# Graph network of four layers on one core: the last 46 steps of three gather passes, placed among the stage that follows

## The chip, the core and the metric

One core of a Trainium2 chip runs the whole program. Its engines work side by side, each from a queue of its own in program order: TensorE (matmuls), VectorE, ScalarE, GpSimd (which also issues the gathers) and SyncE (which issues the other DMAs). The metric is the device time of one execution in microseconds, the median over runs.

## What is computed

`x` has 6250 nodes of 256 features; 100000 edges are sorted by destination. Four layers, each as `x = layernorm(x + layer(x))`:

```
layer 0: graph attention with 8 heads over the edges (softmax by destination)
layer 1: h = relu(layer_norm(segment_sum(norm * (x W1)[src], dst) + b1) * gamma1 + beta1)    # 256 -> 512
         g = relu(layer_norm(segment_sum(norm * (h W2)[src], dst) + b2) * gamma2 + beta2)    # 512 -> 256
layer 2: relu(segment_sum(edge_weight * (x W)[src], dst) + b)
layer 3: two directed products of 64 features, mixed by edge attributes, softmax with 4 heads
```

In layer 1 every node also has an edge to itself, and `norm` is one over the root of both degrees. Since a segment sum commutes with a product from the right, layer 1 and layer 2 are computed as sum over edges first, dense product afterwards where that is cheaper.

## The kernel before

All is float32. Nodes stand in 49 tiles of 128 rows (`NODE_TILES`), edges in 782 chunks of 128 (`CHUNKS`). A *step* is a pair of a chunk and a node tile that the chunk touches; there are at most 782 + 48 = 830 (`STEPS`).

A *pass* (class `EdgePass`) sums rows over edges, and there are three: pass 1 (plain, table `tab_x1`) and pass 2 (plain, `tab_h2`) in layer 1, pass 3 (weighted, `tab_x2`) in layer 2. For each chunk GpSimd gathers 128 rows into one of 60 slots (L1103). For each step a 128x128 one-hot matrix of destinations is made, on ScalarE by an absolute difference and a relu over four steps (L1111, L1116) or, with weights, on VectorE (L1136), eight steps ahead; TensorE multiplies it by the chunk's rows into one of eight PSUM banks (L1130); VectorE adds the bank to the sums of the step's node tile, whose number it has in a register (L1152). Each add waits for the one before. From step 782 on nothing is gathered any more.

Behind each pass stands a stage, which begins when the pass's last add is done (`pass1_over`, `pass2_over`):

- After pass 1 (`close1_*`), for each tile: turn on TensorE (two transposes, L138), copy from PSUM on ScalarE (`keep`, L146), product with `w1` (four matmuls of 512 columns, L153), then on VectorE scale and bias (L1242), statistics (L1245, L1247), reciprocal of ScalarE's root (L1228), normalisation, gamma, beta (L1230 to L1235); relu on ScalarE (L1212), turn and product with `w2` (class `Dense` again), a last scale on ScalarE (L1206). SyncE stores lots of seven tiles to `tab_h2`, and when all are stored, pass 2 gathers.
- After pass 2 (`close2_*`), in lots of seven tiles: degree product on ScalarE (L1326), bias on GpSimd (L1369), a layer norm (class `Norm`: statistics L183, L187, root L194, reciprocal L199, offset L201, scale L208), gamma on VectorE (L1347), beta on GpSimd (L1364), residual on VectorE (L1342), a second norm, a store to `tab_x2`; GpSimd clears the sums for pass 3 (L1360).
- After pass 3 (`close3_*`), for each tile: a dense product, bias and residual on VectorE (L1432, L1434), a norm, a second dense product, a copy into the table of layer 3 (L1422) and a store.

The order on each engine is written out by hand: one loop of rounds per engine, in which an operation on tile `i - lag` stands at its place. A `Dense` has two banks for turned tiles and two for products. What an engine must not pass is a semaphore wait in its queue, for instance

```
            for i in range(NODE_TILES + 7):
                ...
                if inside(i - 2, NODE_TILES):
                    dense1.multiply(e, i - 2, taken1)
                if inside(i, NODE_TILES):
                    dense1.turn(e, i)
```

## Time and profile before

| | us |
|---|---|
| median of 3 runs | 6114.12 (6110.04 to 6130.61) |
| the profiled execution | 6070.19 |
| its span | 6068.4 |

| engine | busy us | share |
|---|---|---|
| TensorE, matmuls (PE) | 4599.5 | 76% |
| TensorE, weight loads (PEld, beside them) | 2506.9 | 41% |
| VectorE (DVE) | 3513.2 | 58% |
| ScalarE (ACT) | 2591.3 | 43% |
| GpSimd (POOL) | 4037.9 | 67% |

The page gives shares over the whole span; the chain is the work that ended last, followed back from the last instruction, and there the matmul of the passes (L1130) has 39%. The three passes run from 1360 to 2373, from 2593 to 3608 and from 3730 to 4746 us. The granted clock of TensorE is given as a share of full speed: 1.00 is 2.4 GHz, 0.50 is 1.2 GHz. Engines are called by the profile's names in the rows. "Idle before" is the time in which an engine did nothing ahead of an instruction, with what released it.

### The profile page before, as it was taken

The numbers are of one execution on the slowest core, as the hardware profiler recorded it, in microseconds if no ns is written. First come the engines' busy times: TensorE is split into PE (matmuls) and PEld (weight loads), VectorE is DVE, ScalarE is ACT, GpSimd is POOL, SyncE is SP. The second block draws the span as 40 slices with busy tenths as digits, with TensorE's granted clock in tenths as the row PEclk, the third lists the DMA queues.
The fourth block names the chain that finished last, engine by engine and source line by source line (L and its number), as shares of the span: only waits on it lengthen the run. The fifth ranks groups of instructions, "written<-read, shape, count | busy, mean of one in ns | idle before, by whom it ended". The sixth has DMA issues, their size and how long they took to land.

```text
span 6068.4 us, 70752 instructions
## 1 busy us (share of the span) xinstructions
PE 4599.5 (76%) x13320; PEld 2506.9 (41%) x13320; DVE 3513.2 (58%) x10769; ACT 2591.3 (43%) x7522; POOL 4037.9 (67%) x4116
## 2 busy tenths in 40 slices
PE   5888888838888888978888863888888856666663
PEld 3666666623333334633333331333333623333331
DVE  4677777873333335833333347555555767777777
ACT  1555555644444444444444452000000456666664
POOL 2777777727777773067777755777777177777772
PEclk8788788866666668966666565665666977777776
DMA  4334334333333331033333312333333122222221
GB/s 129 106 106 107 102 98 107 105 102 109 106 105 105 106 105 50 31 107 106 105 106 106 105 58 85 105 106 105 105 105 105 35 54 53 54 53 53 53 53 55
DMA packets 237655, 539.07 MB, mean 89 GB/s; under 512 B 68266, under 2 KB 120424, under 8 KB 237242
## 3 DMA queue, kind: packets, MB, share of 16 engines
q0 software_dynamic: 180176, 481.36, 29.0%
q1 hardware_dynamic: 57066, 53.19, 2.7%
q8 instruction: 140, 2.29, 0.2%
q14 instruction: 273, 2.24, 0.1%
HBM read 498.15 MB, written 36.14 MB: 88 GB/s over the span
## 4 chain that ended last, share of the span: by engine, by line
PE 63%; issue 14%; DVE 12%; ACT 5%; POOL 2%; DMA 1%; DVEq 1%; ACTq 0%; POOLq 0%
PE bank L1130 39%; PE bank L1526 10%; PE bank L957 7%; PE bank L814 4%; PE bank L802 2%; DVE reg_acc L1152 1%; DVE scratch L183 1%; DVE scratch L201 1%; DVE reg_acc L985 1%; ACT scratch L1541 1%; POOL scratch L1103 1%; POOL reg_x L710 1%; DVE scratch L1242 1%; DVE reg_x L994 1%; ACT scratch L1546 1%
## 5 line engine op out<-in xcount | busy, mean ns | idle before, releaser
L1130 PE MATMUL bank<-scratch 128*128 x4980 | 2544.7, 626 | 707.9 <-issue 313.0
L1152 DVE TENSOR_TENSOR reg_acc<-reg_acc,bank 128x256 f32 x2490 | 1049.5, 422 | 1803.1 <-PE bank L1130 1779.5
L1130 PEld LDWEIGHTS bank<-scratch 128*128 128x128 f32 x4980 | 1136.6, 278 | 2115.8 <-issue 2089.1
L1103 POOL DMA_INDIRECT scratch<-tab_x,src_idx x1564 | 1479.9, 946 | 514.0 <-issue 360.7
L1111 ACT ACTIVATE scratch<-iota_row,dst_loc 128x128 f32<-128x128 f32 x1660 | 660.7, 401 | 1086.1 <-PE bank L1130 1067.4
L1103 POOL DMA_INDIRECT scratch<-tab_h,src_idx x782 | 739.4, 946 | 494.3 <-DMA tab_h<-reg_acc 256.4
L1499 POOL DMA_INDIRECT scratch<-tab_h,src_idx x832 | 853.8, 1026 | 263.8 <-issue 158.2
L1526 PE MATMUL bank<-scratch 128*128 128x260 f32 x1664 | 676.4, 524 | 424.1 <-issue 402.7
L710 POOL DMA_INDIRECT reg_x<-tab_h,src_idx x832 | 810.8, 975 | 280.8 <-issue 178.8
L957 PE MATMUL bank<-reg_x,scratch 128*128 128x265 f32 x1664 | 630.7, 487 | 105.5 <-DVE reg_x L994 62.7
L1526 PEld LDWEIGHTS bank<-scratch 128*128 128x128 f32 x1664 | 326.4, 242 | 741.1 <-issue 702.3
L146 ACT COPY scratch<-bank 128x256 f32<-128x256 f32 (+1 forms) x196 | 76.6, 415 | 1035.0 <-PE bank L138 1035.0
L985 DVE TENSOR_TENSOR reg_acc<-reg_acc,bank 128x265 f32 x832 | 355.0, 427 | 102.5 <-PE bank L957 87.5
L957 PEld LDWEIGHTS bank<-reg_x,scratch 128*128 128x128 f32 x1664 | 309.0, 222 | 251.2 <-DVE reg_x L994 222.7
L994 DVE TENSOR_TENSOR reg_x<-reg_x 128x256 f32<-128x256 f32 x832 | 349.9, 421 | 0.4 <-ACT reg_x L767 0.4
L1639 DVE TENSOR_TENSOR reg_acc<-reg_acc,bank 128x260 f32 x832 | 341.2, 410 | 9.4 <-DVE reg_acc L1633 7.7
L1651 DVE TENSOR_TENSOR scratch<-scratch 128x256 f32<-128x256 f32 x832 | 342.7, 412 | 0.0
L1541 ACT ACTIVATE scratch<-iota_row,dst_loc 128x128 f32<-128x128 f32 x832 | 320.4, 386 | 0.0
L1136 DVE TENSOR_SCALAR scratch<-iota_row,dst_loc,edge_w 128x128 f32<-128x128 f32 x830 | 293.5, 354 | 0.0
L1564 ACT COPY scratch<-scratch 128x4 f32<-128x4 f32 x832 | 152.5, 183 | 323.7 <-PE bank L1526 318.5
L1552 ACT ACTIVATE scratch<-scratch,attr 128x64 f32<-128x64 f32 x832 | 285.9, 344 | 1.0 <-issue 0.9
L725 ACT ACTIVATE scratch<-iota_row,dst_loc 128x128 f32<-128x128 f32 x832 | 280.8, 391 | 0.0
(229 smaller groups left out, 4399.5 us busy)
## 6 DMA issues: line engine op xcount, KB each, us to landing
scratch<-tab_h,src_idx POOLq DMA_INDIRECT x1614, 2.7
scratch<-tab_x,src_idx POOLq DMA_INDIRECT x1564, 2.7
...
```

Source lines behind the costliest of these rows:

```text
L710: e.indirect_dma_start(rows0[:, t % (3 * S), 0:ROW0], None, tab_h0, bass.IndirectOffsetOnAxis(ap=src_idx[:, t:t + 1], axis=0)).then_inc(*g ...
L957: e.matmul(psum[i % BANKS0][:, 0:W0_ROW], hots0[:, i % (2 * S), :], rows0[:, i % (3 * S), :], start=True, stop=True).then_inc(*product0.up)
L985: e.tensor_tensor(v, v, psum[i % BANKS0][:, 0:W0_ROW], ALU.add).then_inc(*added0.up)
L994: e.tensor_tensor(v, v, bcast(row[:, FEAT:ROW0], 2, [P, H, D]), ALU.mult).then_inc(*weighted0.up)
L1103: e.indirect_dma_start(ring_rows[:, j % SLOTS, :], None, self.table, bass.IndirectOffsetOnAxis(ap=src_idx[:, j:j + 1], axis=0)).then_inc(* ...
L1111: e.activation(ring_hots[:, i % HOTS, :], iota_row[:, :], ACT.Abs, scale=-1.0, bias=dst_loc[:, i:i + 1]).then_inc(*self.far.up)
L1130: e.matmul(psum[i % EDGE_BANKS][:, 0:FEAT], ring_hots[:, i % HOTS, :], slot_rows(e, i), start=True, stop=True).then_inc(*self.product.up)
L1152: e.tensor_tensor(v, v, psum[i % EDGE_BANKS][:, 0:FEAT], ALU.add).then_inc(*self.added.up)
L1499: e.indirect_dma_start(rows3[:, t % (3 * GROUP), :], None, tab_h3, bass.IndirectOffsetOnAxis(ap=src_idx[:, t:t + 1], axis=0)).then_inc(*go ...
L1526: e.matmul(psum[i % BANKS][:, 0:WIDE3], hots3[:, i % 12, :], scaled3[:, i % 4, :], start=True, stop=True).then_inc(*product3.up)
L1541: e.activation(hots3[:, i % 12, :], iota_row[:, :], ACT.Abs, scale=-1.0, bias=dst_loc[:, i:i + 1]).then_inc(*far3.up)
L1651: e.tensor_tensor(scaled3[:, s, 0:FEAT].rearrange("p (h d) -> p h d", h=HEADS3), bcast(message[:, s, :], 1, [P, HEADS3, OUT3]), bcast(weig ...
```

## The change

The last 46 steps of each pass (from step `BODY` = 784 on) leave the pass. They are placed in the rounds of the stage behind it: two steps a round after passes 1 and 3, four after pass 2. Tile `i` (after pass 2: lot `i`) of the stage waits for the adds of the steps of round `i`, and from the round in which no steps are left, for the last add. These steps use two PSUM banks, 6 and 7; each `Dense` has one bank for turned tiles instead of two. The lags between the operations of a stage become shorter, so that there are fewer rounds. The stage after pass 2 goes in lots of four (the last has one tile), with gamma on GpSimd; its weights for the last layer are made at the end of VectorE's rounds. All three stages store lots of four. The buffers move to slots that the last steps do not read. The pass itself runs to step 783 as before.

```diff
+BODY = CHUNKS // GROUP * GROUP + GROUP
...
+TAIL_BANK = 6
+LOTS4 = [(a, min(a + 4, NODE_TILES)) for a in range(0, NODE_TILES, 4)]
...
+    def turn_bank(self, j):
+        return self.turn_banks[j % len(self.turn_banks)]
     def turn(self, e, j):
...
+        if j >= len(self.turn_banks):
+            e.wait_ge(*self.kept(j - len(self.turn_banks)))
         for k in range(self.k_chunks):
...
+            t = e.transpose(self.turn_bank(j)[:, k * P:(k + 1) * P], self.source(j)[:, k * P:(k + 1) * P],
                             self.ident[:, :])
         t.then_inc(*self.turned.up)
...
+            def bank(self, i):
+                return psum[TAIL_BANK + i % 2 if i >= BODY else i % EDGE_BANKS][:, 0:FEAT]
+            def tail(self, n, per):
+                return range(min(BODY + n * per, STEPS), min(BODY + (n + 1) * per, STEPS))
+            def tiles_done(self, n, per):
+                return self.added(self.tail(n, per)[-1] if self.tail(n, per) else STEPS - 1)
...
+                    if i >= BODY:
+                        e.wait_ge(*self.added(i - 2))
+                    elif i >= EDGE_BANKS:
                         e.wait_ge(*self.added(i - EDGE_BANKS))
...
+                    e.matmul(self.bank(i), ring_hots[:, i % HOTS, :], slot_rows(e, i),
                              start=True, stop=True).then_inc(*self.product.up)
...
+            def vector(self, e, steps):
+                for i in steps:
+                    if self.weighted:
+                        self.weighted_hots(e, range(i + HOTS_EARLY, min(i + HOTS_EARLY + 1, STEPS)))
                     if i % GROUP == 0:
                         load_tiles(e, "vector", i)
                     e.wait_ge(*self.product(i))
                     if i:
                         e.wait_ge(*self.added(i - 1))
                     v = sums_of(e, i, 0, FEAT)
...
+                    e.tensor_tensor(v, v, self.bank(i), ALU.add).then_inc(*self.added.up)
...
+        dense1 = Dense((s_turned, s_kept, s_product), lambda j: sums[:, j, :], 2, w1, HIDDEN,
+                       free[:, 3 * HIDDEN:4 * HIDDEN], psum[0:1], psum[1:3], ident)
+        dense2 = Dense((s_turned2, s_kept2, s_product2), lambda j: hid[:, j % 3, :], 4, w2, FEAT,
+                       free[:, 4 * HIDDEN:6 * HIDDEN], psum[3:4], psum[4:6], ident)
...
+        def close1_tensor(e):
             e.wait_ge(*loads1.end)
...
+            for i in range(NODE_TILES + 3):
+                edges1.tensor(e, edges1.tail(i, PER1))
+                if inside(i - 3, NODE_TILES):
+                    e.wait_ge(*hidden(i - 3))
+                    dense2.turn(e, i - 3)
+                if inside(i, NODE_TILES):
+                    e.wait_ge(*edges1.tiles_done(i, PER1))
+                    dense1.turn(e, i)
+                if inside(i - 1, NODE_TILES):
+                    dense1.multiply(e, i - 1, taken1)
+                if inside(i - 3, NODE_TILES):
+                    dense2.multiply(e, i - 3, taken2)
+        def close1_scalar(e):
+            e.wait_ge(*edges1.added(BODY - 1))
+            for i in range(NODE_TILES + 3):
+                if i % 2 == 0 and i < SPREAD1:
+                    edges1.scalar(e, edges1.tail(i // 2 + HOTS_EARLY // 4, 4))
+                if inside(i - 3, NODE_TILES):
+                    dense2.keep(e, i - 3)
+                if inside(i, NODE_TILES):
+                    dense1.keep(e, i)
                 if inside(i - 2, NODE_TILES):
...
+                    h = hid[:, (i - 2) % 3, :]
+                    e.wait_ge(*beta1_done(i - 2))
                     e.activation(h, h, ACT.Relu).then_inc(*hidden.up)
+                if inside(i - 1, NODE_TILES):
+                    k = (i - 1) % 2
+                    e.wait_ge(*moment1(i - 1))
+                    if i >= 3:
+                        e.wait_ge(*shift1(i - 3))
+                    e.activation(rstd1[:, k:k + 1], moments1[:, k, 1:2], ACT.Sqrt, bias=eps_col).then_inc(*root1.up)
                 if inside(i - 3, NODE_TILES):
...
+                    e.wait_ge(*dense2.product(i - 3))
+                    e.mul(sums[:, i - 3, :], dense2.out(i - 3), dinv[:, i - 3:i - 2]).then_inc(*taken2.up)
+        def close1_vector(e):
+            e.wait_ge(*loads1.end)
+            for i in range(NODE_TILES + 2):
+                edges1.vector(e, edges1.tail(i, PER1))
                 if inside(i - 1, NODE_TILES):
...
+                    j = i - 1
+                    h, k = hid[:, j % 3, :], j % 2
+                    e.wait_ge(*dense1.product(j))
+                    if j >= 3:
+                        e.wait_ge(*dense2.turned(j - 3))
+                    e.scalar_tensor_tensor(out=h, in0=dense1.out(j), scalar=dinv[:, j:j + 1], in1=bias1, op0=ALU.mult,
+                                           op1=ALU.add).then_inc(*taken1.up)
+                    e.wait_ge(*taken1(j))
+                    e.bn_stats(stats1[:, k, :], h).then_inc(*stat1.up)
+                    e.wait_ge(*stat1(j))
+                    e.bn_aggr(moments1[:, k, :], stats1[:, k, :]).then_inc(*moment1.up)
                     e.wait_ge(*root1(j))
...
+                    e.reciprocal(rstd1[:, k:k + 1], rstd1[:, k:k + 1]).then_inc(*inverse1.up)
                     e.wait_ge(*inverse1(j))
...
+                    e.tensor_scalar(h, h, moments1[:, k, 0:1], rstd1[:, k:k + 1], ALU.subtract,
                                     ALU.mult).then_inc(*shift1.up)
                     e.wait_ge(*shift1(j))
                     e.tensor_tensor(h, h, gamma1, ALU.mult).then_inc(*gamma1_done.up)
                     e.wait_ge(*gamma1_done(j))
                     e.tensor_tensor(h, h, beta1, ALU.add).then_inc(*beta1_done.up)
...
         def close1_sync(e):
...
+            for n, (a, b) in enumerate(LOTS4):
+                e.wait_ge(*taken2(b - 1))
+                e.dma_start(node_rows(tab_h2, a, b), sums[:, a:b, :]).then_inc(*h2_stored.up)
...
+            for i in range(N4):
+                edges2.tensor(e, edges2.tail(i, 4))
...
+            for i in range(N4 + 4):
+                edges2.scalar(e, edges2.tail(i + HOTS_EARLY // 4, 4))
+                if inside(i - 4, N4):
+                    norm_x.scale_of(e, i - 4)
+                if inside(i - 1, N4):
+                    norm_g.root_of(e, i - 1)
+                if inside(i, N4):
+                    e.wait_ge(*edges2.tiles_done(i, 4))
+                    for j in range(*LOTS4[i]):
                         t = e.mul(sums[:, j, :], sums[:, j, :], dinv[:, j:j + 1])
                     t.then_inc(*degree2.up)
...
+                if inside(i - 1, N4):
+                    norm_g.scale_of(e, i - 1)
+                if inside(i - 3, N4):
+                    norm_x.root_of(e, i - 3)
         def close2_vector(e):
...
+            e.wait_ge(*loads2.end)
+            for i in range(N4 + 4):
+                if inside(i - 4, N4):
+                    norm_x.inverse_of(e, i - 4)
+                edges2.vector(e, edges2.tail(i, 4))
+                if inside(i - 1, N4):
+                    e.wait_ge(*biased2(i - 1))
+                    norm_g.moment_of(e, i - 1)
+                if inside(i - 3, N4):
+                    x = some(x_sb, LOTS4[i - 3])
+                    e.wait_ge(*beta2_done(i - 3))
+                    e.scalar_tensor_tensor(out=x, in0=some(sums, LOTS4[i - 3]), scalar=0.0, in1=x, op0=ALU.max,
+                                           op1=ALU.add).then_inc(*residual2.up)
+                if inside(i - 1, N4):
+                    norm_g.inverse_of(e, i - 1)
+                if inside(i - 3, N4):
+                    e.wait_ge(*residual2(i - 3))
+                    norm_x.moment_of(e, i - 3)
             weights3_vector(e)
...
         def close2_gpsimd(e):
...
+            e.wait_ge(*loads2.end)
+            for i in range(N4 + 3):
+                if inside(i - 2, N4):
+                    v = some(sums, LOTS4[i - 2])
+                    n = LOTS4[i - 2][1] - LOTS4[i - 2][0]
+                    e.wait_ge(*norm_g.scaled(i - 2))
+                    e.tensor_tensor(v, v, bcast(gamma2, 1, [P, n, FEAT]), ALU.mult).then_inc(*gamma2_done.up)
+                    e.wait_ge(*gamma2_done(i - 2))
+                    e.tensor_tensor(v, v, bcast(beta2, 1, [P, n, FEAT]), ALU.add).then_inc(*beta2_done.up)
+                if inside(i, N4):
+                    v = some(sums, LOTS4[i])
+                    n = LOTS4[i][1] - LOTS4[i][0]
+                    e.wait_ge(*degree2(i))
+                    e.tensor_tensor(v, v, bcast(bias2, 1, [P, n, FEAT]), ALU.add).then_inc(*biased2.up)
+                if inside(i - 3, N4):
+                    e.wait_ge(*residual2(i - 3))
+                    e.memset(some(sums, LOTS4[i - 3]), 0.0).then_inc(*cleared2.up)
         def close2_sync(e):
...
+            for i, (a, b) in enumerate(LOTS4):
+                e.wait_ge(*norm_x.scaled(i))
+                e.dma_start(node_rows(tab_x2, a, b), x_sb[:, a:b, :]).then_inc(*x2_stored.up)
...
+        dense_l2 = Dense((s_turned, s_kept, s_product), lambda j: sums[:, j, :], 2, wl2, FEAT, free[:, 0:2 * FEAT],
+                         psum[0:1], psum[1:3], ident)
...
+                         free[:, 4 * FEAT:6 * FEAT], psum[3:4], psum[4:6], ident)
...
+            for i in range(NODE_TILES + 7):
+                edges3.tensor(e, edges3.tail(i, PER3))
+                if inside(i - 5, NODE_TILES):
+                    e.wait_ge(*norm_l2.scaled(i - 5))
+                    dense_l3.turn(e, i - 5)
+                if inside(i, NODE_TILES):
+                    e.wait_ge(*edges3.tiles_done(i, PER3))
+                    dense_l2.turn(e, i)
                 if inside(i - 7, NODE_TILES):
...
+                    dense_l3.multiply(e, i - 7, taken_l3)
+                if inside(i - 1, NODE_TILES):
+                    dense_l2.multiply(e, i - 1, taken_l2)
+        def close3_scalar(e):
+            e.wait_ge(*edges3.added(BODY - 1))
+            for i in range(NODE_TILES + 6):
+                if inside(i - 4, NODE_TILES):
+                    norm_l2.scale_of(e, i - 4)
+                if inside(i - 6, NODE_TILES):
+                    dense_l3.keep(e, i - 6)
+                if inside(i, NODE_TILES):
+                    dense_l2.keep(e, i)
                 if inside(i - 2, NODE_TILES):
...
+                    norm_l2.root_of(e, i - 2)
+        def close3_vector(e):
+            e.wait_ge(*edges3.added(BODY - 1))
+            for i in range(NODE_TILES + 8):
+                edges3.vector(e, edges3.tail(i, PER3))
+                if inside(i - 3, NODE_TILES):
+                    norm_l2.inverse_of(e, i - 3)
                 if inside(i - 8, NODE_TILES):
...
+                    j = i - 8
                     e.wait_ge(*dense_l3.product(j))
...
+                    if j >= 8 and j % 4 == 0:
+                        e.wait_ge(*h3_stored[j // 4 % 2](j // 8 - 1))
+                    e.tensor_copy(table3[:, j % 8, :], dense_l3.out(j)).then_inc(*taken_l3.up)
+                if inside(i - 2, NODE_TILES):
+                    j = i - 2
                     v, x = biased_ring[:, j % 2, :], x_sb[:, j, :]
                     e.wait_ge(*dense_l2.product(j))
                     e.tensor_tensor(v, dense_l2.out(j), bias_l2, ALU.add).then_inc(*taken_l2.up)
                     e.wait_ge(*taken_l2(j))
                     e.scalar_tensor_tensor(out=x, in0=v, scalar=0.0, in1=x, op0=ALU.max,
                                            op1=ALU.add).then_inc(*residual_l2.up)
+                    e.wait_ge(*residual_l2(j))
+                    norm_l2.moment_of(e, j)
         def close3_gpsimd(e):
             for j in range(NODE_TILES):
...
+                e.wait_ge(*dense_l2.turned(j))
                 e.memset(acc[:, j, 0:FEAT + HEADS3], 0.0).then_inc(*cleared_l2.up)
...
         def close3_sync(e):
...
+            e.wait_ge(*edges3.product(BODY - 1))
             e.dma_start(src_idx[:, :], src_dram).then_inc(*src_by_step.up)
...
+            for n, (a, b) in enumerate(LOTS4):
+                e.wait_ge(*taken_l3(b - 1))
+                e.dma_start(node_rows(tab_h3, a, b), table3[:, n % 2 * 4:n % 2 * 4 + b - a, :]).then_inc(
+                    *h3_stored[n % 2].up)
...
+            edges1.tensor(e, range(BODY))
...
+            edges3.weighted_hots(e, range(HOTS_EARLY))
+            edges3.vector(e, range(BODY))
...
+            edges1.scalar(e, range(BODY + HOTS_EARLY))
```

`weighted_hots` holds the body of the former `weighted_hot` in a loop; `Norm` takes a list of lots and the size of its ring; `some(view, lot)` is a slice of tiles.

## Rows read from the trace of the kernel before

**Rows 1.** Windows: busy us (instructions) of PE, PEld, DVE, ACT, POOL; clock; DMA.

```profile
2341.70:2373.10 31.40, 24.15 (x87) 13.88 (x85) 19.38 (x46) 17.00 (x43) 0.00 (x0) 1.00 0.00 1
2373.10:2592.80 219.70, 208.46 (x882) 141.16 (x882) 178.11 (x343) 100.28 (x246) 0.03 (x1) 0.99 0.09 31
3607.70:3729.90 122.20, 2.14 (x9) 1.85 (x9) 100.90 (x257) 71.40 (x161) 67.18 (x21) 0.50 0.16 53
4713.00:4745.60 32.60, 24.96 (x92) 14.59 (x90) 28.32 (x86) 0.00 (x0) 0.00 (x0) 1.00 0.00 1
4745.60:4842.80 97.20, 91.38 (x588) 81.37 (x588) 83.79 (x345) 65.17 (x196) 15.46 (x50) 0.98 0.13 41
2700.00:3500.00 800.00, 676.97 (x1281) 297.75 (x1281) 270.05 (x641) 356.64 (x801) 605.06 (x640) 0.61 0.37 105
```

**Rows 2.** Groups of instructions on VectorE, 2341.7 to 2373.1: busy, mean ns, idle before.

```profile
L1152 DVE TENSOR_TENSOR reg_acc<-reg_acc,bank 128x256 f32 x46 | 19.4, 421 | 12.3 <-DVE reg_acc L1152 8.2 <-PE bank L1130 4.1
```

**Rows 3.** Timeline of one tile after pass 1: start us, us, engine, line, operation.

```profile
2482.10 0.75 DVE L1242 SCALAR_TENSOR_TENSOR scratch<-bank,dinv,reg_w 128x512 f32<-128x512 f32 x1
2484.16 0.16 DVE L1228 RECIPROCAL scratch<-scratch 128x1 f32<-128x1 f32 x1 [0.36 <-ACT scratch L1216]
2486.27 0.74 DVE L1242 SCALAR_TENSOR_TENSOR scratch<-bank,dinv,reg_w 128x512 f32<-128x512 f32 x1
...
2480.30 1.95 PE L153 MATMUL bank<-reg_w,scratch 128*128 128x512 f32 x4
2482.09 0.38 PE L138 MATMUL bank<-ident,reg_acc 128*128 128x128 f32 x2
```

**Rows 4.** Timeline of one tile after pass 3, VectorE and ScalarE.

```profile
4796.69 0.29 DVE L1422 COPY scratch<-bank 128x136 f32<-128x136 f32 x1
4797.61 0.18 DVE L187 BATCH_NORM_AGGREGATE scratch<-scratch 128x2 f32<-128x6 f32 x1
4798.48 0.29 DVE L1422 COPY scratch<-bank 128x136 f32<-128x136 f32 x1
...
4796.24 0.62 ACT L146 COPY scratch<-bank 128x256 f32<-128x256 f32 x2
4796.75 0.61 ACT L208 ACTIVATE reg_x<-reg_x,scratch 128x256 f32<-128x256 f32 x1
```

**Rows 5.** Timeline from the last add of pass 1 to the first tile of its stage.

```profile
2372.63 0.42 DVE L1152 TENSOR_TENSOR reg_acc<-reg_acc,bank 128x256 f32 x1 [0.22 <-DVE reg_acc L1152]
...
2373.11 0.66 PE L138 MATMUL bank<-ident,reg_acc 128*128 128x128 f32 x4 [4.25 <-DVE reg_acc L1152]
...
2377.90 0.75 DVE L1242 SCALAR_TENSOR_TENSOR scratch<-bank,dinv,reg_w 128x512 f32<-128x512 f32 x1 [4.84 <-PE bank L153]
```

**Rows 6.** Timeline, SyncE: issue of the last store after pass 1.

```profile
2588.03 0.36 SPq L1252 DMA_DIRECT2D tab_h<-reg_acc  x1
```

**Rows 7.** Timeline after pass 2, in two stretches, lots of seven tiles.

```profile
3633.27 3.96 POOL L1364 TENSOR_TENSOR reg_acc<-reg_acc,reg_w 128x1792 f32<-128x1792 f32 x1 [1.96 <-DVE reg_acc L1347]
3633.33 3.92 DVE L201 SCALAR_TENSOR_TENSOR scratch<-scratch 128x7 f32<-128x7 f32 x1
...
3640.93 2.88 ACT L1326 ACTIVATE reg_acc<-reg_acc,dinv 128x256 f32<-128x256 f32 x7
...
3705.84 3.54 ACT L208 ACTIVATE reg_x<-reg_x,scratch 128x256 f32<-128x256 f32 x7
3707.57 1.59 POOL L1360 MEMSET reg_acc<- 128x1792 f32 x1 [4.90 <-DVE reg_x L1342]
3707.65 0.17 DVE L201 SCALAR_TENSOR_TENSOR scratch<-scratch 128x7 f32<-128x7 f32 x1
3707.74 2.38 DVE L183 BATCH_NORM_STATS2 scratch<-reg_x 128x6 f32<-128x256 f32 x7
3709.11 3.98 POOL L1364 TENSOR_TENSOR reg_acc<-reg_acc,reg_w 128x1792 f32<-128x1792 f32 x1
3710.15 0.58 DVE L187 BATCH_NORM_AGGREGATE scratch<-scratch 128x2 f32<-128x6 f32 x7
```

289 lines of the change are left out of this document (66 added, 223 removed).

## The prediction

> **What bounds the kernel now.** I read the page first. Its slices show three long even stretches, the gather passes, with something else between them, and its chain gives the largest share to the matmul of the passes; that says where the time is, not what the change is worth. Then the windows. A pass shows GpSimd with a gather under way three quarters of the time and TensorE at a granted clock of 0.61 [rows 1]; the change leaves the first 784 of the 830 steps of a pass as they are, so I take nothing from these stretches and read only from the add of step 783 to the first gather after the next stage. Cut so, the three places take 31.4 + 219.7 = 251.1 us after pass 1, 31.3 + 122.2 = 153.5 us after pass 2 (its tail taken as long as that of pass 1), and 32.6 + 97.2 = 129.8 us after pass 3 [rows 1]. The first term of each is the 46 steps that move.
>
> In that tail 46 adds take 31.4 us, 0.68 us each, of which 0.42 us is the add and most of the rest the wait for the add before it [rows 1, 2]. VectorE bounds it; no gather is left.
>
> Last the timeline of one tile in each stage. After pass 1 VectorE's first operation of a tile starts at 2482.10 and that of the next at 2486.27: 4.17 us a tile, with one hole of 0.36 us, where it waits for ScalarE's root [rows 3]; TensorE is busy 208.5 of the 219.7 us [rows 1]. Both engines are full, and 49 x 4.17 = 204.3 us is the body of the stage. After pass 2 no engine is full (VectorE 101, ScalarE 71, GpSimd 67 of 122 us [rows 1]): a pipeline of lots of seven tiles whose fill and drain cost much. After pass 3 one tile takes 1.79 us [rows 4], again with VectorE and TensorE nearly full [rows 1].
>
> **The change, stage by stage.** The work of the tail does not shrink: its 46 matmuls, 46 adds and their one-hot tiles remain. What can be saved is idle time into which they fit, and after pass 1 VectorE has almost none.
>
> *After pass 1.* In the new order VectorE's round i is the two adds of round i, then the whole of tile i-1. TensorE's round i is two edge matmuls, the turn of hidden tile i-3, **a wait for the adds of round i**, the turn of tile i, the first product of tile i-1, the second product of tile i-3. So the product that VectorE needs for tile i-1 stands behind a wait for adds that VectorE makes just before. Queued behind the waiting turn are that product, for which VectorE waits, and the second product of tile i-3, for which ScalarE waits. In the 22 rounds 1 to 22, which have both adds and a tile, VectorE stands still from its second add until TensorE has seen it, turned a tile and multiplied. The price of this hand-over: 0.06 us from the end of the add to the turn (2373.05 to 2373.11, [rows 5]); the two transposes, 0.38 us at most [rows 3], of which I count 0.25 because the next matmul may start before they end; 1.95 us for the four 512-wide matmuls [rows 3]; about 0.1 us back. That is 2.35 us. The round is then 0.68 + 0.42 = 1.1 us of adds, 2.35, and 4.17 of the tile: 7.6 us. Beside the 4.17, TensorE does the rest of a tile (4.17 - 1.95 - 0.25 = 2.0) and the next two edge steps (at most 2 x 0.68), 3.4 us, which is hidden. ScalarE's one-hot tiles are made eight steps ahead and are hidden too.
>
> Sum: two opening rounds with four adds (2.7), a first turn and one hand-over (3.3), 6; 22 x 7.6 = 167; the other 27 tiles x 4.17 = 113; the drain. The drain now is 251.1 - 31.4 - 4.9 (last add to first tile operation, [rows 5]) - 204.3 = 10.5 us, of which 4.8 is the last store from its issue to the first gather [rows 1, 6]. The last lot will be one tile instead of seven and the lag shorter; I take 7.5. Together 293.5 against 251.1: **+42 us**. Bounds: a hand-over of nothing, -10; one at half the clock, where the matmuls take twice as long, +90. I stay at 2.35, since the tail itself, where TensorE has about as much to do per us as in these rounds, was granted 1.00 [rows 1].
>
> *After pass 2.* Lots of four with lags of one to four rounds replace lots of seven with lags of up to ten. GpSimd gets the gamma product from VectorE. The weights of the last layer move from VectorE's start to its end: ten small copies, each shorter than an add, at most 4 us, beside the last scale, the store and the first gather; without that cover they would cost these 4. From [rows 7], for four tiles: moments 4/7 of (2.38 + 0.58) = 1.7 us; a scale on ScalarE 2.0, the degree products 1.65; a GpSimd operation 2.27, a clear 0.9; four adds 2.7 [rows 2]. From the end of a round's adds: moments 1.7, root 0.35, degree products 1.65, scale 2.0, root 0.35, reciprocal and offset 0.5, the next adds 2.7: 9.3 us. GpSimd's three operations and a clear, 7.7 us, fit beside it. I take 9.5, as the residual can meet a GpSimd operation. Opening to the end of round 4's adds: two rounds of adds alone (6), then 6.5, 6.2 and 11.4, while bias, gamma and beta queue up on GpSimd: 30. Seven rounds of 9.5: 66.5. Then five rounds without adds, whose last lot is one tile, and a one-tile store: 28. Together 124.5 against 153.5: **-29 us**. The lower bound: GpSimd alone needs 49 x (3 x 0.57 + 0.23) = 95 us and some 17 at the ends, 112, so -41. The upper one is the port.
>
> A VectorE operation with two SBUF inputs stood 3.92 us beside a GpSimd product of 3.96 us, and the same operation took 0.17 us while GpSimd only cleared [rows 7]. The Trainium skill (SBUF — State Buffer, "Who interferes with whom") says that a VectorE instruction with two SBUF inputs contends with a GpSimd instruction that reads SBUF, not with one that only writes it; by that rule, with which the rows agree, gamma on GpSimd is one more operation to stand behind. From the rows alone: three VectorE operations a round (two offsets, one residual) can each stand behind a 2.27 us operation; if each waits half of one, 1.2 us, 12 rounds cost 43 us more and the stage comes out at about +15.
>
> *After pass 3.* Here VectorE uses the product of tile i-2, which TensorE makes a round earlier, so no hand-over stands in the round. Two one-hot tiles and adds (2 x 0.68) and about 1.9 us of the tile make 3.3 us a round for 21 rounds, no better than now (1.79 + 1.4). But the moments now end VectorE's round, and their reciprocal comes early in the next; with no adds between, the root is exposed, 0.36 us as in the other stage [rows 3]. And each dense layer has one turning bank instead of two: a turn waits for ScalarE's copy of the tile before, which is issued behind the scale of the same round. From the end of a round's moments: root 0.36, scale 0.61, copy 0.35 [rows 4], TensorE's share of a tile 1.79, VectorE's bias, residual and moments 1.5, five waits of 0.06: 4.9 us for two rounds, 2.45 a tile in the 28 rounds without adds, where a tile takes 1.79 now. Sum: opening 3, 21 x 3.3, 28 x 2.45, the last copies 4.5, the store of one tile 2.6: 148 against 129.8: **+18 us** (bounds 0, if TensorE runs far enough ahead, and +30).
>
> SP issues 13 stores instead of 7 in each stage and the index load after pass 3 some 33 us earlier; it has nothing else to do there, and the gathers wait for the last store as now. No gather is moved past anything.
>
> Sum: 42 - 29 + 18 = **+31 us**. The profiled execution took 6070 us (span 6068), 44 below the median of the runs, 6114; I add the difference to both: 6101 for a profiled execution, **6145** for the runs. Less than 0.3% (18 us) can't be told from no change here.
>
> **Rivals.** *Slow clock in the lock-step (12%).* TensorE idles some 2 us in each round of 7.6. In a pass, with idle time in every step, the mean was 0.61 [rows 1]. At half the clock the 2.2 us of turn and product in each hand-over double: 22 x 2.2 = +48, 6193. For it: the pass. Against: the tail at 1.00. The Trainium skill (TensorE: Matmul & The Clock Gate, "Part 1: The HAM clock gate") has the slow level as the default, which activity lifts; the two windows agree.
>
> *Port (9%).* GpSimd's third operation holds up VectorE as worked out above: +15 in place of -29, 6189. For it: the 3.92 us row. Against: in the round above the offsets fall where GpSimd clears or waits.
>
> *No difference (17%).* The stage after pass 2 runs at GpSimd's pace (-41), that after pass 3 loses nothing: 42 - 41 + 0, 6115. Against: the chain of 9.3 us a round is longer than GpSimd's 7.7.
>
> *The other side: true overlap after pass 1 (10%).* If TensorE has the product of tile i-1 ready when VectorE asks for it, the hand-over costs nothing, that stage gives -10 and all 6145 - 52 = 6093. It decides below 1.8 us of hand-over (no difference to be told) and below 0.1 (faster). For it: TensorE has room in each round, and from round 23 on it does run ahead. Against: the wait stands ahead of the product in its queue.
>
> **How the numbers follow.** The forecast has 52%, by itself 6125 to 6165. Faster by over 0.3%: the overlap and a little of the third rival, 12%. Within 0.3%: most of the third and the low edge of the forecast, 20%. Slower: the rest, 68%. The range from 6100 to 6190 leaves out the overlap and the upper half of the two slow rivals.
>
> **What would show it.** Right: in rounds 1 to 22 after pass 1 VectorE's first operation of a tile idles some 2.3 us for TensorE, at a spacing of 7.6 us, and 4.17 from round 23; from the add of step 783 to the first gather some 293 us. After pass 2 some 125, lots about 9.5 apart. After pass 3 some 148, with a reciprocal that idles for the root in the second half. Wrong: a spacing near 5.3 after pass 1, a stage after pass 2 that is longer than now, or a gain after pass 3.

## The result: 0.9% slower, and where the three stages stand

The changed kernel took 6154.57 us (median of 10 runs, 6136.02 to 6191.45) against 6108.46 us for the kernel before (median of 10, 6090.96 to 6130.61); the ratio is 1.0087, 95% interval 1.0063 to 1.0111. The forecast was 6145, in a range from 6100 to 6190.

The two profiled executions differ by more, 6157.28 against 6070.19 us. Of these 87 us, 28 lie before the first gather of pass 1 (1359.0 and 1387.2 us), in code that the change doesn't touch; in all thirteen profiles of this study that gather starts anywhere between 1353 and 1413 us. So a stage is compared by its own time, from the end of the add of step 783 to the first gather behind the stage:

| kernel | after pass 1 | after pass 2 | after pass 3 | sum |
|---|---|---|---|---|
| before | 251.4 | 154.3 | 129.3 | 535.0 |
| changed | 295.4 | 137.2 | 160.4 | 593.0 |
| forecast of the changed | 293.5 | 124.5 | 148 | 566 |

The sum of the differences, +44.0 - 17.1 + 31.1 = +58 us, agrees with the ratio (0.87% of 6108 is 53). Where an experiment leaves a stage alone, its time shows how far such a number repeats: 295.4 to 299.0, 137.1 to 137.2 and 155.8 to 160.4 us.

The windows of the changed kernel that answer to those of [rows 1] (from, to, length; busy us and instructions of TensorE, its weight loads, VectorE, ScalarE, GpSimd; granted clock; DMA share, GB/s): the rounds with adds and the rest of the stage after pass 1, the stage after pass 2, the two parts of the stage after pass 3.

```profile
2369.40:2538.80 169.40, 119.04 (x452) 79.61 (x450) 95.43 (x192) 60.50 (x150) 0.00 (x0) 0.93 0.04 13
2538.80:2664.80 126.00, 120.75 (x522) 82.31 (x522) 102.23 (x197) 59.14 (x144) 0.00 (x0) 1.00 0.10 36
3647.70:3784.90 137.20, 44.99 (x101) 23.94 (x99) 103.20 (x320) 91.48 (x217) 100.07 (x53) 0.57 0.14 47
4768.20:4846.50 78.30, 63.52 (x314) 47.20 (x312) 62.41 (x215) 27.76 (x78) 6.91 (x22) 0.96 0.06 17
4846.50:4928.50 82.00, 61.82 (x366) 48.81 (x366) 57.71 (x214) 41.90 (x119) 8.49 (x27) 0.95 0.11 33
```

In the first line no engine is full: TensorE is busy 70% of the time, VectorE 56%. Before, they were busy 95% and 81% of this stage [rows 1]. In the second line, where no adds are left, it is 96% and 81% again.

One round with adds after pass 1, in the timeline of the changed kernel (start us, us, engine, line, operation, idle before and its releaser). L1177 is the add, L151 the turn of tile i, L166 the products (the row ends within the second one: it has the four matmuls of tile i-1 and three of the eight of tile i-3), L1258 VectorE's first operation on tile i-1:

```profile
2452.27 0.41 DVE L1177 TENSOR_TENSOR reg_acc<-reg_acc,bank 128x256 f32 x1
2452.90 0.42 DVE L1177 TENSOR_TENSOR reg_acc<-reg_acc,bank 128x256 f32 x1 [0.22 <-DVE reg_acc L1177]
2453.38 0.44 PE L151 MATMUL bank<-ident,reg_acc 128*128 128x128 f32 x2 [1.51 <-DVE reg_acc L1177]
2453.65 2.53 PE L166 MATMUL bank<-reg_w,scratch 128*128 128x512 f32 x7
2455.57 0.75 DVE L1258 SCALAR_TENSOR_TENSOR scratch<-bank,dinv,reg_w 128x512 f32<-128x512 f32 x1 [2.25 <-PE bank L166]
```

The two engines take turns: TensorE idles 1.51 us for VectorE's second add, turns the tile, multiplies, and VectorE idles 2.25 us for that product. After pass 3, without adds, one tile takes 2.40 us in the changed kernel where it took 1.79 [rows 4]. In the same view (L199 moments, L206 root, L220 scale, L211 reciprocal, L159 ScalarE's copies of turned tiles):

```profile
4882.36 0.18 DVE L199 BATCH_NORM_AGGREGATE scratch<-scratch 128x2 f32<-128x6 f32 x1
4882.57 0.29 ACT L206 ACTIVATE scratch<-scratch,small 128x1 f32<-128x1 f32 x1 [0.19 <-DVE scratch L199]
4882.78 0.58 ACT L220 ACTIVATE reg_x<-reg_x,scratch 128x256 f32<-128x256 f32 x1
4882.90 0.16 DVE L211 RECIPROCAL scratch<-scratch 128x1 f32<-128x1 f32 x1 [0.36 <-ACT scratch L206]
4883.27 0.35 ACT L159 COPY scratch<-bank 128x256 f32<-128x256 f32 x1
4883.76 0.41 PE L151 MATMUL bank<-ident,reg_x 128*128 128x128 f32 x2 [0.45 <-ACT scratch L159]
```

Two waits stand in this round: VectorE's for the root (0.36 us), and TensorE's turn for a copy that ScalarE makes behind the root and the scale (0.45 us). Which of them sets the 2.40 us is a question for the experiments.

### The profile page after: what moved, and what is told of

Read it like the earlier page. It is cut to its first block, busy times and chain, and to the rows that moved or that the text cites. A ratio compares the mean times of both kernels' runs of the same rounds, so it can differ in the third digit from the quotient of the medians.

```text
span 6155.5 us, 70997 instructions
## 1 busy us (share of the span) xinstructions
PE 4702.0 (76%) x13320; PEld 2555.2 (42%) x13320; DVE 3503.5 (57%) x10792; ACT 2597.8 (42%) x7534; POOL 4072.1 (66%) x4147
## 4 chain that ended last, share of the span: by engine, by line
PE 64%; issue 14%; DVE 11%; ACT 5%; POOL 3%; DMA 1%; DVEq 1%; ACTq 0%; POOLq 0%
PE bank L1157 39%; PE bank L1553 9%; PE bank L970 7%; PE bank L827 4%; PE bank L815 2%; POOL scratch L1116 1%; DVE reg_acc L1177 1%; PE bank L166 1%; DVE reg_acc L998 1%; DVE scratch L195 1%; ACT scratch L1568 1%; POOL reg_x L723 1%; DVE scratch L213 1%; DVE scratch L1258 1%; DVE scratch L1261 1%
## 5 line engine op out<-in xcount | busy, mean ns | idle before, releaser
L1157 PE MATMUL bank<-scratch 128*128 x4980 | 2602.3, 637 | 591.3 <-issue 277.3
L1177 DVE TENSOR_TENSOR reg_acc<-reg_acc,bank 128x256 f32 x2490 | 1048.6, 421 | 1804.3 <-PE bank L1157 1786.7
L1157 PEld LDWEIGHTS bank<-scratch 128*128 128x128 f32 x4980 | 1160.5, 283 | 2026.6 <-issue 1997.9
L1136 ACT ACTIVATE scratch<-iota_row,dst_loc 128x128 f32<-128x128 f32 x1660 | 657.2, 400 | 1079.5 <-PE bank L1157 1063.0
L970 PE MATMUL bank<-reg_x,scratch 128*128 128x265 f32 x1664 | 646.2, 499 | 99.0 <-DVE reg_x L1007 59.5
L1553 PEld LDWEIGHTS bank<-scratch 128*128 128x128 f32 x1664 | 327.0, 242 | 743.1 <-issue 702.2
L159 ACT COPY scratch<-bank 128x256 f32<-128x256 f32 (+1 forms) x196 | 79.4, 420 | 1088.9 <-PE bank L151 1084.0
L1568 ACT ACTIVATE scratch<-iota_row,dst_loc 128x128 f32<-128x128 f32 x832 | 320.4, 386 | 0.0
L827 PEld LDWEIGHTS bank<-adst,scratch 128*128 128x128 f32 x1664 | 271.7, 243 | 39.2 <-issue 32.9
```

The lines of the kernel that those rows point to most:

```text
L827: m = e.matmul(bank_d[:, t % S * H:(t % S + 1) * H], hots_t[:, c % 2, n * P:(n + 1) * P], adst[:, bass.DynSlice(tile_value(e, "tensor", t) ...
L970: e.matmul(psum[i % BANKS0][:, 0:W0_ROW], hots0[:, i % (2 * S), :], rows0[:, i % (3 * S), :], start=True, stop=True).then_inc(*product0.up)
L1136: e.activation(ring_hots[:, i % HOTS, :], iota_row[:, :], ACT.Abs, scale=-1.0, bias=dst_loc[:, i:i + 1]).then_inc(*self.far.up)
L1157: e.matmul(self.bank(i), ring_hots[:, i % HOTS, :], slot_rows(e, i), start=True, stop=True).then_inc(*self.product.up)
L1177: e.tensor_tensor(v, v, self.bank(i), ALU.add).then_inc(*self.added.up)
L1553: e.matmul(psum[i % BANKS][:, 0:WIDE3], hots3[:, i % 12, :], scaled3[:, i % 4, :], start=True, stop=True).then_inc(*product3.up)
```

## The experiments

All are edits of the changed kernel. Stage times are taken as in the table above, from one profiled execution of each; a ratio is given where the kernel was run 8 to 12 times.

### The tails in front again

```diff
-        PER1 = 2
+        PER1 = 46
...
-                edges2.vector(e, edges2.tail(i, 4))
+                edges2.vector(e, edges2.tail(i, 46))
...
-        PER3 = 2
+        PER3 = 46
```

> All 46 steps stand in front of each of the three stages again (two PSUM banks, as in the changed kernel); the order, the single turning banks, the shorter lags and the lots of four stay. Times are from the end of the add of step 783 to the first gather behind the stage; the changed kernel has 295.4, 137.2 and 160.4 us there, the kernel before 251.4, 154.3 and 129.3. Theory: after pass 1 the loss comes from the interleaving alone (TensorE's wait for the adds of the round ahead of the product that VectorE needs), so the stage goes back to 32 + 5 + 48 x 4.17 + 11 = about 248. After pass 2 the gain comes from the interleaving: with the tail in front 32 + 13 rounds of about 8 (GpSimd's three operations and a clear) + 25 = about 160, worse than before. After pass 3 the loss is the root that no other work covers, 2.40 us a tile: 32 + 3 + 48 x 2.40 + 14 = about 164, as in the changed kernel. In sum 6154 - 47 + 23 + 4 = about 6134. Rival: after pass 1 the single turning bank and the shorter lags cost the time, then the stage stays over 280. Rival after pass 2: the lots of four make the gain, then it stays under 140. Rival after pass 3: the interleaving costs, then the stage falls to about 130.

Measured: 251.7, 159.2 and 167.4 us; the whole 6132.95, ratio to the kernel before 1.0048 (1.0026 to 1.0070). The three places add up to 43 us above the kernel before, at the upper end of what this interval allows (16 to 43 us). Its windows, tail and stage, three times:

```profile
2395.80:2432.60 36.80, 29.86 (x92) 13.55 (x90) 19.44 (x47) 20.03 (x48) 0.00 (x0) 1.00 0.00 1
2432.60:2647.50 214.90, 206.47 (x882) 138.71 (x882) 178.24 (x343) 100.62 (x246) 0.00 (x1) 0.99 0.09 31
3630.40:3667.30 36.90, 29.83 (x92) 13.65 (x91) 19.38 (x46) 18.87 (x45) 0.00 (x0) 1.00 0.01 1
3667.30:3789.60 122.30, 1.97 (x8) 1.78 (x8) 100.30 (x274) 75.95 (x173) 105.45 (x52) 0.51 0.16 53
4772.60:4810.30 37.70, 29.98 (x92) 13.54 (x90) 28.72 (x84) 0.00 (x0) 0.00 (x0) 1.00 0.04 12
4810.30:4940.00 129.70, 99.58 (x588) 77.78 (x588) 93.98 (x345) 69.25 (x196) 15.47 (x50) 0.97 0.09 27
```

After pass 1 the interleaving alone costs the 44 us; shorter lags and the single bank cost nothing there (214.9 against 219.7 in [rows 1]), while the tail on its two banks takes 36.8 instead of 31.4. After pass 2 the new lots and gamma on GpSimd by themselves are worth nothing, 122.3 against 122.2: the gain comes only when the tail stands among them. After pass 3 the stage itself is 129.7 instead of 97.2: what loses the time is the order or the banks, not the steps.

### After pass 1: the product ahead of the wait

First with the product at the front of the round, then between the other turn and this one.

```diff
                 edges1.tensor(e, edges1.tail(i, PER1))
+                if inside(i - 1, NODE_TILES):
+                    dense1.multiply(e, i - 1, taken1)
                 if inside(i - 3, NODE_TILES):
                     e.wait_ge(*hidden(i - 3))
                     dense2.turn(e, i - 3)
                 if inside(i, NODE_TILES):
                     e.wait_ge(*edges1.tiles_done(i, PER1))
                     dense1.turn(e, i)
-                if inside(i - 1, NODE_TILES):
-                    dense1.multiply(e, i - 1, taken1)
```

> After pass 1 TensorE's first product of tile i-1 stands ahead of the turn of tile i, so ahead of the wait for the adds of round i; nothing else is changed. Theory (the wait ahead of the product makes the lock-step): VectorE finds the product ready after its two adds, the idle 2.25 us are gone, rounds 1 to 22 take 1.1 + 4.17 = 5.3 us instead of 7.48 and more, the stage falls from 295 by 22 x 2.3 = 50 to about 245, the whole to about 6105. Rival (the two PSUM banks of the tail: matmul and add wait for each other in turn): the rounds stay at 7 us or more, with VectorE's adds waiting for the edge matmuls, and the stage stays over 285. Rival (TensorE's work of a round, with a lower granted clock, is the next bound): rounds of 6 to 6.5 us, stage about 265, TensorE's idle time near nothing.

Measured: 265.2 us, ratio to before 1.0038 (1.0020 to 1.0057). VectorE's long idle is gone, but rounds with adds take 5.69 us and, against what I expected, those without rise from 4.17 to 4.82. The timeline shows a new wait (hidden turn, ScalarE's copy of it, second product):

```profile
2445.69 0.60 PE L151 MATMUL bank<-ident,scratch 128*128 128x128 f32 x4
2446.32 0.86 ACT L159 COPY scratch<-bank 128x512 f32<-128x512 f32 x2 [2.54 <-PE bank L151]
2446.96 1.99 PE L166 MATMUL bank<-reg_w,scratch 128*128 128x256 f32 x8 [0.46 <-ACT scratch L159]
```

The first product used to stand between that turn and the second product and covered the copy; moved away, it left TensorE idle 0.46 us in each round. The 265 us are also what the last rival gave, but not for its reason: it had rounds of 6 to 6.5 us and a full TensorE, which was busy 91% of the time with adds here. The next order tells the two apart.

```diff
                     dense2.turn(e, i - 3)
+                if inside(i - 1, NODE_TILES):
+                    dense1.multiply(e, i - 1, taken1)
                 if inside(i, NODE_TILES):
                     e.wait_ge(*edges1.tiles_done(i, PER1))
                     dense1.turn(e, i)
-                if inside(i - 1, NODE_TILES):
-                    dense1.multiply(e, i - 1, taken1)
```

> After pass 1 TensorE's order in a round is: edge matmuls, turn of hidden tile i-3, first product of tile i-1, then the wait for the adds and the turn of tile i, second product of tile i-3. With the product at the very front the stage took 265 us: rounds of 5.69 with adds and of 4.82 without, in which TensorE stood 0.46 us for ScalarE's copy of the turned hidden tile. Theory (the wait ahead of the product is the whole loss, and that copy the rest): with the first product between that turn and the second product the copy is hidden again; rounds without adds fall to 4.17, rounds with adds to about 5.4 (VectorE's 1.1 + 4.17, TensorE's 5.2 to 5.5), the stage to about 245, the whole to about 6103. Rival (a round needs TensorE for 5.7 us whatever the order): rounds stay at 5.7 and the stage falls only by the rounds without adds, 27 x 0.65 = 18, to 247 or more with TensorE idle near nothing in the rounds with adds; the two are told apart by the spacing of the rounds with adds. Rival (the tail and the stage hinder each other in PSUM or at the clock): rounds without adds stay above 4.5.

Measured: 240.3 us; rounds of 5.14 to 5.37 with adds (two of 5.89), 4.17 without. The whole took 6099.11, ratio to before 0.9990 (0.9962 to 1.0018). Exchanging these two gives back 55 us and puts the stage 11 below the kernel before. Windows, with adds and without:

```profile
2372.80:2489.60 116.80, 108.64 (x456) 72.44 (x454) 94.91 (x195) 62.05 (x150) 0.00 (x0) 1.00 0.05 19
2489.60:2613.10 123.50, 118.74 (x518) 80.80 (x518) 101.81 (x196) 61.25 (x144) 0.00 (x0) 1.00 0.10 36
```

TensorE is busy 93% of the time with adds, at a granted clock of 1.00.

### After pass 3: two loops of one length

```diff
-                if inside(i - 3, NODE_TILES):
-                    norm_l2.inverse_of(e, i - 3)
...
                     e.scalar_tensor_tensor(out=x, in0=v, scalar=0.0, in1=x, op0=ALU.max,
                                            op1=ALU.add).then_inc(*residual_l2.up)
+                if inside(i - 3, NODE_TILES):
+                    norm_l2.inverse_of(e, i - 3)
```

> After pass 3 VectorE's reciprocal and offset of tile i-3 stand behind the bias and the residual of tile i-2 instead of at the start of the round; nothing else is changed. Theory (VectorE's own loop with the exposed root is the bound: 1.86 us of its work and 0.54 from the moments over the root to the reciprocal): in the 28 rounds without adds the spacing falls from 2.40 to about 1.9, the stage from 160.4 to about 147. Rival (the chain of two rounds over ScalarE's copy and the single turning bank is the bound, 4.8 us for two rounds, as I added it up beforehand): the two operations now stand inside that chain, and the spacing stays at 2.40 or rises to 2.55; the stage stays at 160 or more.

Measured: 159.2 us; the spacing without adds alternates between 2.15 and 2.77, 4.92 for two rounds. VectorE no longer waits for the root, but for TensorE's product (0.56 us), which stands behind a turn that waits 0.79 us for the copy:

```profile
4882.25 0.58 ACT L220 ACTIVATE reg_x<-reg_x,scratch 128x256 f32<-128x256 f32 x1
4882.74 0.35 ACT L159 COPY scratch<-bank 128x256 f32<-128x256 f32 x1
4883.23 0.41 PE L151 MATMUL bank<-ident,reg_x 128*128 128x128 f32 x2 [0.79 <-ACT scratch L159]
4885.23 0.42 DVE L1455 TENSOR_TENSOR scratch<-bank,reg_w 128x256 f32<-128x256 f32 x1 [0.56 <-PE bank L166]
```

So my theory of the root alone fell, and the chain of two rounds held. Then that chain by itself:

```diff
-                if inside(i - 6, NODE_TILES):
-                    dense_l3.keep(e, i - 6)
                 if inside(i, NODE_TILES):
                     dense_l2.keep(e, i)
+                if inside(i - 5, NODE_TILES):
+                    dense_l3.keep(e, i - 5)
```

> After pass 3 ScalarE's copy of the turned tile for the second dense layer is made in the round of its turn and ahead of the root, not in the next round behind the scale; so the turn of the next tile no longer waits for a copy that stands behind VectorE's moments. Nothing else is changed. Theory (without adds VectorE and the root are the bound): the spacing without adds stays at 2.40; in the rounds with adds, 3.47 now, where TensorE waits 0.48 us for that copy, it falls to VectorE's own 3.2; the stage falls by 21 x 0.25 = 5 to about 155. Rival (the copy and the single bank bound the rounds without adds): their spacing falls to about 1.9 and the stage to about 145.

Measured: 158.2 us, 2.40 without adds, 3.47 with adds, where 3.2 was expected. Without adds the root now holds the round. Each edit alone leaves the other loop at the same length. Both at once:

> After pass 3 both edits at once: reciprocal and offset behind the residual on VectorE, and ScalarE's copy for the second dense layer ahead of the root. Each alone left the spacing without adds at 2.40 (the late root: 4.92 for two rounds). Theory: two loops of the same length, 2.40 us, bound the rounds without adds, VectorE's own with the root and the chain of two rounds over ScalarE's copy and the single turning bank; with both opened the spacing falls to 1.9 (VectorE's own 1.86) and the stage by 27 x 0.5 = 13 to about 146. Rival (only one loop, another than these, is the bound, such as TensorE's 1.9 us with the wait for a turn): the spacing stays above 2.2. In the rounds with adds, 3.47, nothing changes by either: there the edge matmuls of the next round stand behind the turn that waits for the adds.

Measured: 137.9 us; 1.80 a tile without adds, as in the kernel before; with adds still 3.47. That settles it: two loops of about 2.40 us, each hidden by the other. The single turning banks are still there, so they cost nothing once the copy comes early: it was the order. Of the 22.5 us that the stage gains, 17 lie in the rounds without adds, the rest at its ends. What is left are the rounds with adds, where the next edge matmuls stand behind products behind the wait for the adds. On top of both edits, the turn behind the products:

```diff
-                if inside(i, NODE_TILES):
-                    e.wait_ge(*edges3.tiles_done(i, PER3))
-                    dense_l2.turn(e, i)
...
                     dense_l2.multiply(e, i - 1, taken_l2)
+                if inside(i, NODE_TILES):
+                    e.wait_ge(*edges3.tiles_done(i, PER3))
+                    dense_l2.turn(e, i)
```

> The late root and the early copy after pass 3, which brought the stage to 137.9 us with 1.80 a tile in the rounds without adds, and besides TensorE's turn of tile i, with its wait for the adds of the round, stands behind both products of the round instead of ahead of them. Theory (the rounds with adds take 3.47 us because the edge matmuls of the next round stand behind products that stand behind the wait for the adds of this one, a second and smaller lock-step): the rounds with adds fall to VectorE's own 3.2 us, the stage by 21 x 0.27 = 6 to about 132. Rival (TensorE's or VectorE's work of 3.47 us fills the round anyway): the spacing stays at 3.47 and the stage at 138. Rival (the turn of tile i now comes too late for its copy and the product of the next round): rounds without adds rise above 1.9 and the stage to over 140.

Measured: 154.4 us. The theory and the last rival hold, each in its own rounds: 3.02 with adds, but 2.78 without, because ScalarE's copy, root and scale now wait for the late turn, and the other turn for them:

```profile
4873.09 0.38 PE L151 MATMUL bank<-ident,reg_acc 128*128 128x128 f32 x2
4873.51 0.65 ACT L159 COPY scratch<-bank 128x256 f32<-128x256 f32 x2 [1.46 <-PE bank L151]
4874.04 0.31 ACT L206 ACTIVATE scratch<-scratch,small 128x1 f32<-128x1 f32 x1
4874.30 0.41 PE L151 MATMUL bank<-ident,reg_x 128*128 128x128 f32 x2 [0.83 <-ACT scratch L159]
```

### After pass 2: what the shared work with GpSimd costs

In the norms of this stage alone:

```diff
-        e.scalar_tensor_tensor(out=self.off[:, self.ring(i)], in0=self.moments[:, self.ring(i), 0], scalar=-1.0,
-                               in1=self.rstd[:, self.ring(i)], op0=ALU.mult, op1=ALU.mult).then_inc(*self.shift.up)
...
+            for j in self.tiles(i):
+                k = j % self.ring_n
+                t = e.tensor_scalar(self.off[:, k:k + 1], self.moments[:, k, 0:1], self.rstd[:, k:k + 1], -1.0,
+                                    ALU.mult, ALU.mult)
```

> After pass 2 the offset of a norm is made on VectorE by one small operation per tile with a single input from SBUF and two scalars, instead of one operation per lot with two inputs from SBUF; nothing else is changed. In the changed kernel that operation takes 0.16 us in the middle of the stage and 2.0 to 2.3 us in the first and the last rounds, always beside a GpSimd product of 2.35 us. Theory (two inputs from SBUF make it stand behind GpSimd): the small operations take 0.1 to 0.2 us each everywhere; of some 8 such waits of 2 us about half lie on the path at the two ends, the stage falls from 137.2 to about 130. Rival (VectorE is held up by something else there, whatever the form of the operation): one of the small operations takes 2 us beside a GpSimd product, and the stage stays at 137. Rival (the waits are hidden anyway): short operations, and the stage stays at 137 within 1.

Measured: 133.4 us. The groups of the stage in the changed kernel, residual and offset (busy us, mean ns, idle before), and then in this one:

```profile
L1365 DVE SCALAR_TENSOR_TENSOR reg_x<-reg_acc,reg_x 128x1024 f32<-128x1024 f32 x12 | 21.3, 1773 | 0.0
L213 DVE SCALAR_TENSOR_TENSOR scratch<-scratch 128x4 f32<-128x4 f32 x24 | 15.6, 648 | 0.8
```

```profile
L1372 DVE SCALAR_TENSOR_TENSOR reg_x<-reg_acc,reg_x 128x1024 f32<-128x1024 f32 x12 | 18.9, 1576 | 0.0
L219 DVE TENSOR_SCALAR scratch<-scratch 128x1 f32<-128x1 f32 x98 | 14.3, 207 | 0.9
```

All 98 small operations took 201 to 215 ns, also beside GpSimd's products, so the wait belongs to the form of the offset. The two forms differ in their inputs from SBUF, two and one, but also in operation and size, and the inputs were not changed by themselves. To the end of round 4's adds this saves 4.5 us (32.3 instead of 36.9), from the last add to the gather 1.9 (32.4 instead of 34.3); in the middle, where no offset waited, four operations for one make a round of some 10.0 out of 9.6.

```diff
...
+                    e.tensor_tensor(v, v, bcast(gamma2, 1, [P, n, FEAT]), ALU.mult).then_inc(*gamma2_done.up)
                 edges2.vector(e, edges2.tail(i, 4))
...
-                    e.tensor_tensor(v, v, bcast(gamma2, 1, [P, n, FEAT]), ALU.mult).then_inc(*gamma2_done.up)
                     e.wait_ge(*gamma2_done(i - 2))
```

> After pass 2 the product with gamma is VectorE's again, ahead of the adds of a round; GpSimd keeps bias, beta and the clear. Theory (VectorE with ScalarE's scale is the loop of 9.55 us, GpSimd is not): a product of 128x1024 on VectorE takes about 1.1 us (1.9 us for seven tiles before), the rounds go to about 10.6 us and the stage from 137 to about 147, less what GpSimd no longer delays at the ends, 3 to 6: about 143. Rival (what GpSimd does beside VectorE costs more than that): the stage falls below 137, to about 130. In any case fewer of VectorE's operations with two inputs stand beside a GpSimd product.

Measured: 143.2 us, rounds of 10.6. The same two groups and gamma:

```profile
L1370 DVE SCALAR_TENSOR_TENSOR reg_x<-reg_acc,reg_x 128x1024 f32<-128x1024 f32 x12 | 16.8, 1403 | 0.0
L1362 DVE TENSOR_TENSOR reg_acc<-reg_acc,reg_w 128x1024 f32<-128x1024 f32 x12 | 15.2, 1267 | 6.4 <-ACT reg_acc L220 6.4
L213 DVE SCALAR_TENSOR_TENSOR scratch<-scratch 128x4 f32<-128x4 f32 x24 | 4.2, 175 | 0.8
```

The offset no longer waits (175 ns), but with gamma's 1.27 us on VectorE the round grows by 1.0. The expected 143 came out of other parts than expected: the middle is 6.0 us longer, and the ends together save nothing, since the adds of round 4 end at 39.8 us instead of 36.9 and the last add is 31.3 us ahead of the gather instead of 34.3. The move to GpSimd was right in the opening and the middle of the stage and cost 3.0 us at its end.

### All mends together

> All mends at once on the changed kernel: after pass 1 the first product between the turn of the hidden tile and the wait for the adds, after pass 2 the offset with one input, after pass 3 the late root, the early copy and the turn behind the products. Theory (the stages are apart from each other, a pass between them): 240 + 133 + 132 = 505 us against 535 of the kernel before and 593 of the changed one, so 30 us faster than before: about 6070, ratio 0.995. Rival (what a stage gains is given back in the pass behind it, whose start shifts): the whole stays within 0.3% of the kernel before although the three stages are shorter.

Measured: 240.7, 133.3 and 155.7 us; 6098.51, ratio 0.9993 (0.9967 to 1.0019). Two stages as expected, the third with the 2.78 us of the late turn: this failed in the stage itself, not in the pass behind it. Then the late turn only while there are adds:

```diff
-                if inside(i, NODE_TILES):
+                if inside(i, NODE_TILES) and not edges3.tail(i, PER3):
...
+                if edges3.tail(i, PER3):
+                    e.wait_ge(*edges3.tiles_done(i, PER3))
+                    dense_l2.turn(e, i)
```

> The mends together as before, except that after pass 3 TensorE's turn of tile i stands behind the products only in the rounds that have adds, and ahead of them from then on. Theory (in the rounds with adds the late turn frees the edge matmuls, 3.02 instead of 3.47 us; in the others it holds up ScalarE's root and scale behind the copy of the turned tile, 2.78 instead of 1.80): 3.0 with adds and 1.8 without, the stage after pass 3 at 137.9 - 20 x 0.45 = 129, and 240.5 + 133.4 + 129 = 503 us for the three against 535 before, so 0.5% faster than before, ratio 0.995. Rival (the change of order between the two kinds of rounds leaves the later rounds in the slow rhythm): 2.4 or more without adds, stage 145 or more, and a whole within 0.3% of the kernel before.

Measured: 240.3, 133.4 and 129.2 us, 502.9 in sum (expected 503); 3.02 with adds and 1.80 without after pass 3. The whole took 6058.14 against 6097.55, ratio 0.9939 (0.9914 to 0.9965): faster than both kernels. Its three stages:

```profile
2355.10:2595.50 240.40, 227.42 (x974) 153.23 (x972) 196.74 (x390) 123.41 (x294) 0.03 (x1) 1.00 0.08 28
3578.20:3711.70 133.50, 45.10 (x101) 23.89 (x99) 98.92 (x393) 91.72 (x217) 101.61 (x53) 0.56 0.14 49
4695.30:4824.50 129.20, 115.54 (x680) 90.92 (x678) 111.20 (x430) 67.45 (x196) 15.42 (x50) 0.99 0.10 31
```

## Why the prediction came out as it did

The direction and the hand-over were right, and the time lay in the range. The sum of the stages was 27 us too low, +31 where +58 was measured, 25 of it at the two ends of the last two stages. That 6145 came within 10 us of the median is in part luck: it was counted from 6114, where ten runs gave 6108 for the kernel before, and the medians differ by 46 us, the stages of the two profiles by 58.

**After pass 1**, +42 forecast, +44 measured. The hand-over: 2.25 us idle for 2.35; the round 7.48 for 7.6, in 13 of the 21 spacings. The other eight took 8.2 to 9.2 us, 8.6 us more in all, at a granted clock of 0.81 to 0.91 in each; of the thirteen, eight had 1.00. There the rival of the slow clock was partly true. Two windows of 7.5 us in the changed kernel show it:

```profile
2430.00:2437.50 7.50, 5.18 (x22) 3.63 (x22) 4.48 (x9) 2.14 (x5) 0.00 (x0) 1.00 0.00 0
2445.00:2452.50 7.50, 6.87 (x22) 4.50 (x22) 3.87 (x8) 2.26 (x5) 0.00 (x0) 0.77 0.06 22
```

The same 22 matmuls take 6.87 instead of 5.18 us where the granted clock has fallen to 0.77, a mean of the levels of 2.4 (1.00) and 1.2 GHz. In both, TensorE had been idling some 2 us in each round. The Trainium skill (TensorE: Matmul & The Clock Gate, "Part 1: The HAM clock gate") lets activity lift the clock; the order that keeps TensorE busy 93% had 1.00 throughout. That the idle time brought the falls is read from these traces, not shown by an experiment of its own. That the sum came out within 2 us is luck as well: it had this clock at nothing, and it counted the adds and the hand-over of round 1 twice, in the opening and among the 22 rounds, 3.4 us too much. The rival on the other side, true overlap, failed for the reason given against it, the wait ahead of the product: with the two exchanged it came, 11 us below the kernel before where that rival had 10.

**After pass 2**, -29 forecast, -17 measured. Rounds of 9.6 us in the middle, for 9.5. The step that failed is the size of the ends: the adds of round 4 ended at 36.9 us instead of 30, and from the last add to the gather it took 34.3 instead of 28. The price was in the rival of the port, which I had spread over the rounds instead of putting it where GpSimd works without a pause. In the timeline of the changed kernel, opening and middle:

```profile
3664.04 2.35 POOL L1383 TENSOR_TENSOR reg_acc<-reg_acc,reg_w 128x1024 f32<-128x1024 f32 x1
3664.08 2.33 DVE L213 SCALAR_TENSOR_TENSOR scratch<-scratch 128x4 f32<-128x4 f32 x1
3671.10 2.36 POOL L1383 TENSOR_TENSOR reg_acc<-reg_acc,reg_w 128x1024 f32<-128x1024 f32 x1
3671.27 3.26 DVE L1365 SCALAR_TENSOR_TENSOR reg_x<-reg_acc,reg_x 128x1024 f32<-128x1024 f32 x1
3673.41 3.33 POOL L1388 TENSOR_TENSOR reg_acc<-reg_acc,reg_w 128x1024 f32<-128x1024 f32 x1
3686.18 1.19 DVE L1365 SCALAR_TENSOR_TENSOR reg_x<-reg_acc,reg_x 128x1024 f32<-128x1024 f32 x1
...
3707.02 0.16 DVE L213 SCALAR_TENSOR_TENSOR scratch<-scratch 128x4 f32<-128x4 f32 x1
3707.44 2.35 POOL L1388 TENSOR_TENSOR reg_acc<-reg_acc,reg_w 128x1024 f32<-128x1024 f32 x1 [1.62 <-ACT reg_acc L1346]
```

In the middle the offset falls where GpSimd waits for ScalarE, as argued; at the ends it stands behind a product, as in the first stretch of [rows 7]. The offset's share is shown: 6.4 of the 13 us that the two ends were too long (3.8 net, since four operations for one lengthen the middle). Three residuals at the ends took 2.2 to 3.3 us, 4.9 more in all than at 1.19 each; how much of that lay on the path, and how much is plain fill and drain, was not separated.

**After pass 3**, +18 forecast, +31 measured. Rounds without adds 2.40 for 2.45; with adds 3.46 on average for 3.3, since a hand-over does stand there, by way of the next edge matmuls, where I had said there was none. That is some 3 us; the rest of the miss is again the ends: 10.0 us to the first bias instead of 3, and 13.9 from the last bias to the gather instead of 9.5. The opening has waits of 1.0, 1.5 and 3.2 us for edge matmuls, the later two at a granted clock of 0.50. Where this stage was left alone, the opening took 7.5 to 10.0 us and the end 11.9 to 14.3, so part of this varies between executions; what the rest of the end is made of stays open. The mechanism was named as one chain, root, scale, copy, single bank; the runs show two loops, the root on VectorE and the copy behind it on ScalarE, each 2.40 us.

The rival "no difference" wanted the stage after pass 2 at GpSimd's pace, 112 us; it stayed 25 above that. Of this 12 us are the seven rounds, 9.4 us on average instead of GpSimd's 7.7, as argued against it; the rest lies at the ends. And the stage after pass 3 lost 31 us, where that rival had nothing.
